# The last four row tiles' residual: four adding transfers instead of six, four tiles loaded and added on an engine

## The chip, the cores and the metric

One Trainium2 chip, all 8 cores. The time is the device time of the slowest core in microseconds, the median of several executions of one program.

## The reference, cut to what matters

A sandwich layer on x of shape (4, 2048, 2048), float32:

```python
x = x + layernorm(attn(layernorm(x), wq, wk, wv, wo))
x = x + layernorm(ffn(layernorm(x), gate_w, ..., down_w, down_scale))
# ffn: silu(h @ Wg.T) * (h @ Wu.T) @ Wd.T with W = (w - 128) * scale
```

The change touches only the last addition: the second line's "x +", where x is the result of the first line (the residual) and the other term is y, the layer norm of the down projection.

## The kernel before, in words

Each core owns 1024 rows of x (8 row tiles of 128) by 2048 columns. After the attention part the residual of each row tile is written to the output tensor `out` in HBM (L500) and leaves SBUF. The feed-forward part follows; its down projection is done in eight passes of Strassen-like products, seven by blocks and the last (`i = FULL`) in an order written out by hand, row group by row group, so that the row tiles finish one after another. All five engines have their own instruction list, written by hand, and wait for one another by semaphores.

The accumulators of the down projection fill SBUF: `c.acc` holds for each tile t and column quarter q a block of 128x512 float32, and the fourth quarter of tiles 4 to 7 lies apart in `c.acc3`. What is left free at that time is one block of 8 KB a partition at 192 KB. The tiles are finished in the order `TILES = [0, 4, 1, 5, 2, 6, 3, 7]`. For the n-th of them:

- GpSimd (`scale`, L695) and DVE (`scaled`, L1795) multiply the four quarters by the column scale; GpSimd also adds some products that ScalarE copied out of PSUM (`read`, L1285; `add`, L688);
- DVE takes the statistics (L1718, L1810) and ScalarE works out 1/std and -mean/std (`final`, L1092 to L1293);
- n < NACC = 6: ScalarE normalises in place (L1304 and, for tiles 4 to 7, L1307), and GpSimd issues a DMA with `accum_op=add` from the accumulator to `out` (`accumulate`, L704, and L707 for the quarter that lies apart). HBM's old value is the residual. These DMAs are on the software queue, in order;
- n = 6, 7: SP has loaded the residual back into SBUF (`c.xr[n - 6]`, L537), the first before the last pass and the second once the first adding transfer has landed (it goes into tile 0's accumulator). ScalarE adds -mean/std to it in halves of 1024 columns (L1300), DVE computes acc * rstd + xr (L1823, L1826, L1828), and SP stores each half (L542) on the hardware queue.

SP's list ends with waits for all adding transfers (L545) and all stores (L546). Then each engine drains and all five meet at a barrier (L167), at which GpSimd collects the others.

In GpSimd's list the last row group's work stands in this order: `add(7)`, `add(8)`, `accumulate(3)`, `add(9)`, `accumulate(4)`, `add(10)`, `accumulate(5)`.

Of the kernel before, what the change touches and what calls it, by code (L numbers as in the profile page):

```python
# [13 lines left out]
OP = mybir.AluOpType  # L14
ACT = mybir.ActivationFunctionType
# [5 lines left out]
KB = 1024  # L21

NX = 16
NP = 8
# [19 lines left out]
HS = 40  # L44
STORED = list(range(11)) + [15]
NSP = len(STORED)
NACC = 6

# [56 lines left out]
class Chain:  # L107
# [9 lines left out]
    def wait(self):  # L117
# [9 lines left out]
zp_rdy b_rdy w_z w_prep prod copied c_pool c_dve  # L127
zp_act zp_dve t_rdy s_rdy dn rd
l1 l2 l3_ l4 l5 l6 l7 rd_s1 rd_s2 sum_y sum_z2 rd_act pool_add sum_s4
y_pool y_dve y_mv y_rstd y_nmr y_fin xr_done out_add  # L130
self_dve self_act self_pool""".split()
GROUPS = [("x_in", XS), ("wk_in", 4), ("wv_in", 4), ("wq_in", 2), ("q_in", 2), ("xo_in", 2), ("x2_st", 2), ("xt_in", 2), ("l3_in", 2),
          ("wc_in", 2), ("w_in", WB),
          ("hs_st", NSP), ("wd_in", 8), ("h_in", 4), ("dq_in", 2), ("xr_in", 2), ("ac_st", NACC)]
Sems = namedtuple("Sems", SEMS + [n for n, _ in GROUPS])


def build_nc():
    nc = bass.Bass("TRN2", target_bir_lowering=False)
    c = Ctx()  # L140
# [26 lines left out]
    with ExitStack() as top:  # L167
# [12 lines left out]
        def vf(off, cols, parts=128):  # L180
            return slab[0:parts, off // 2:off // 2 + 2 * cols].bitcast(F32)
# [59 lines left out]
                "T4": vb(136 * KB, 4096)}  # L241
        c.stage = [vf((152 + 2 * i) * KB, 512) for i in range(2)]
        c.dsc_b = [vf((184 + 4 * i) * KB, 1024) for i in range(2)]
        c.xr = [vf(192 * KB, 2048).rearrange("p (q r) -> p q r", q=4),
                c.acc.rearrange("p (u r) -> p u r", r=512)[:, 0:25:8]]

        c.pview = lambda i, first, dist, n: vb((184 + 2 * i) * KB + 2 * first, n * dist).rearrange(
            "p (a r) -> p a r", a=n)[:, :, 0:64]
# [93 lines left out]
def acc(c, q, t, n=1):  # L342

    if q == 3 and t >= 4:
        return c.acc3[:, (t - 4) * 512:(t - 4 + n) * 512]
    return c.acc[:, (q * 8 + t) * 512:(q * 8 + t + n) * 512]


def acc_rows(c, t):

    nq = 4 if t < 4 else 3
    return nq, c.acc.rearrange("p (u r) -> p u r", r=512)[:, t:t + 8 * nq - 7:8]
# [72 lines left out]
TILES = [0, 4, 1, 5, 2, 6, 3, 7]  # L425
# [15 lines left out]
def sp_program(c, e):  # L441
    s = c.s

    def xt(t):

        e.wait_ge(s.ln_done, t + 1)

        e.wait_ge(s.v_mm, t - FS + 1)
        if t >= NK + FS:
            e.wait_ge(s.own_cp, t - NK - FS + 1)  # L450
        e.dma_start_transpose(out=c.fm[t % FS].rearrange("p (d o) -> p d o", d=16),
                              in_=c.l1[t % 2]).then_inc(s.xt_in[t % 2], 16)

    for t in range(NX):
        if t == XS:

            e.wait_ge(s.wk_in[2], 16)
        if t == NK:

            e.wait_ge(s.wv_in[2], 16)  # L460
        if t >= XS:
            e.wait_ge(s.ln_done, t - XS + 1)
        e.dma_start(out=c.xt[t % XS], in_=c.xb[t * 128:(t + 1) * 128, :]).then_inc(s.x_in[t % XS], 16)
        if t == 0:
            e.dma_start(out=c.eye_f[:], in_=c.eye).then_inc(s.eye_in, 16)
        if t == XS:
            e.dma_start(out=c.kcos_s, in_=c.kcos).then_inc(s.const_in, 16)
            e.dma_start(out=c.ksin_s, in_=c.ksin).then_inc(s.const_in, 16)
        if t == NK:
            e.dma_start(out=c.kT[64:65, :], in_=c.ones).then_inc(s.ones_in, 16)  # L470
            e.dma_start(out=c.qcos_s[:], in_=c.qcos).then_inc(s.const_in, 16)
            e.dma_start(out=c.qsin_s[:], in_=c.qsin).then_inc(s.const_in, 16)
            e.dma_start(out=c.mask_s[:], in_=c.mask).then_inc(s.const_in, 16)
        if t - XS >= NK:
            xt(t - XS)
    for t in range(NX - XS, NX):
        xt(t)


    for g in range(NG):  # L480
        if g >= 2:

            e.wait_ge(s.s_mm, 36 * (g - 1))
        elif g == 0:

            e.wait_ge(s.own_cp, NX - NK)
        for hf in range(2):
            e.wait_ge(s.q_rot, g * 2 + hf + 1)
            e.dma_start_transpose(out=c.qT128[g % 2][:, hf * 2048:(hf + 1) * 2048].rearrange("p (a t) -> p a t", a=16),
                                  in_=c.qrot[g][:, hf].rearrange("p h t r -> p (h t r)")).then_inc(s.q_in[hf], 16)  # L490


    for hf in range(2):
        e.wait_ge(s.q_in[hf], 16 * NG)
    e.dma_start(out=c.xo[0], in_=c.xown[0:128, :]).then_inc(s.xo_in[0], 16)
    e.wait_ge(s.pv_mm, NST)
    e.dma_start(out=c.xo[1], in_=c.xown[128:256, :]).then_inc(s.xo_in[1], 16)
    for p in range(NP):
        e.wait_ge(s.x2_add, p + 1)
        e.dma_start(out=c.out[p * 128:(p + 1) * 128, :], in_=c.ap[p % 2]).then_inc(s.x2_st[p % 2], 16)  # L500
        if p + 2 < NP:
            e.dma_start(out=c.xo[p % 2], in_=c.xown[(p + 2) * 128:(p + 3) * 128, :]).then_inc(s.xo_in[p % 2], 16)

        e.wait_ge(s.l3_done, p + 1)
        e.dma_start_transpose(out=c.ln3.rearrange("p (d o) -> p d o", d=16)[:, :, p * 128:(p + 1) * 128],
                              in_=c.l3[p % 2]).then_inc(s.l3_in[p % 2], 16)


    for n, unit in enumerate(STORED):
        e.wait_ge(s.h_done, 8 * (unit + 1))  # L510
        at = (unit % 10) * 4096
        rows = c.hslot[:, at:at + 4096].rearrange("p (b t) -> p b t", b=4)
        for r in range(2):
            e.dma_start(out=c.hscr[n, r].rearrange("p (b t) -> p b t", b=4),
                        in_=rows[:, :, r * 512:(r + 1) * 512]).then_inc(s.hs_st[n], 16)


    for u in range(1, 4):
        for n, name in enumerate(QUARTERS):

            e.wait_ge(s.dn, 14 * (2 * u - 1) + 2 * n + 2)
            r, k = {"A11": (0, 0), "S3": (1, 0), "A22": (1, 1), "A12": (0, 1)}[name]
            for x in range(2):
                at = STORED.index(UNIT_SETS[u][2 * k + x])
                e.wait_ge(s.hs_st[at], 32)
                e.dma_start(out=token_block(c, u, name)[:, 4 * x:4 * x + 4, :],
                            in_=c.hscr[at, r].rearrange("p (b t) -> p b t", b=4)).then_inc(s.h_in[n], 16)

    for k in range(2):
        e.dma_start(out=c.dsc_b[k], in_=c.dsc[:, k * 1024:(k + 1) * 1024].partition_broadcast(128)).then_inc(s.dq_in[k], 16)  # L530
    for k in range(2):
        e.wait_ge(s.x2_st[k], 4 * 16)
    for n in range(NP - NACC):
        t = TILES[NACC + n]
        if n:
            e.wait_ge(s.ac_st[0], 16)
        e.dma_start(out=c.xr[n], in_=c.out[t * 128:(t + 1) * 128, :].rearrange("p (q r) -> p q r", q=4)).then_inc(s.xr_in[n], 16)  # L537
    for n in range(NP - NACC):
        t = TILES[NACC + n]
        for hf in range(2):  # L540
            e.wait_ge(s.out_add, 2 * n + hf + 1)
            e.dma_start(out=c.out[t * 128:(t + 1) * 128, hf * 1024:(hf + 1) * 1024].rearrange("p (q r) -> p q r", q=2),  # L542
                        in_=c.xr[n][:, 2 * hf:2 * hf + 2]).then_inc(s.out_st, 16)
    for n in range(NACC):
        e.wait_ge(s.ac_st[n], 16 if TILES[n] < 4 else 32)  # L545
    e.wait_ge(s.out_st, 4 * 16)  # L546

# [2 lines left out]
def pool_program(c, e):  # L552
# [162 lines left out]
    for g in range(1, 4):  # L715
        add(3 * g - 2)
        add(3 * g - 1)
        if g >= 2:
            accumulate(2 * g - 3)
        add(3 * g)  # L720
        accumulate(2 * g - 2)
    add(10)
    accumulate(5)

# [359 lines left out]
def act_program(c, e):  # L1086
# [200 lines left out]
    def final(n):  # L1287
# [5 lines left out]
        e.activation(out=c.nmr[:, k:k + 1], in_=c.negm[:, k:k + 1], func=ACT.Identity,  # L1293
                     bias=0.0, scale=c.rstd[:, k:k + 1]).then_inc(s.y_nmr, 1)
        e.wait_ge(s.y_nmr, n + 1)
        if n >= NACC:
            e.wait_ge(s.xr_in[n - NACC], 16)
            for hf in range(2):
                half = c.xr[n - NACC][:, 2 * hf:2 * hf + 2]
                e.activation(out=half, in_=half, func=ACT.Identity, bias=c.nmr[:, k:k + 1],  # L1300
                             scale=1.0).then_inc(s.xr_done, 1)
            return
# [25 lines left out]
def dve_program(c, e):  # L1328
# [485 lines left out]

    def residual(n):

        t, k, x = TILES[n], n % 2, n - NACC
        nq, rows = acc_rows(c, t)
        for hf in range(2):
            e.wait_ge(s.xr_done, 2 * x + hf + 1)  # L1820
            half = c.xr[x][:, 2 * hf:2 * hf + 2]
            if nq == 4 or hf == 0:
                ins = e.scalar_tensor_tensor(out=half, in0=rows[:, 2 * hf:2 * hf + 2], scalar=c.rstd[:, k:k + 1],  # L1823
                                             in1=half, op0=OP.mult, op1=OP.add)
            else:
                e.scalar_tensor_tensor(out=half[:, 0], in0=rows[:, 2], scalar=c.rstd[:, k:k + 1],  # L1826
                                       in1=half[:, 0], op0=OP.mult, op1=OP.add)
                ins = e.scalar_tensor_tensor(out=half[:, 1], in0=acc(c, 3, t), scalar=c.rstd[:, k:k + 1],  # L1828
                                             in1=half[:, 1], op0=OP.mult, op1=OP.add)
            ins.then_inc(s.out_add, 1)  # L1830

    for g in range(4):
        last_read(g, "s1")
# [123 lines left out]
```

## Time and profile before

| | us |
|---|---|
| time, median of 3 runs | 1875.97 (1875.07 to 1876.04) |
| the profiled execution's own time | 1872.51 |
| its span (first to last instruction), slowest core (core 1) | 1871.0 |
| spans of the eight cores | 1856.5 to 1871.0 |
| TensorE busy (core 1) | 1772.6 (95%) |
| VectorE (DVE), ScalarE (ACT), GpSimd (POOL) busy | 1201.0, 1044.7, 570.1 |

The profiled execution lies 3.5 us under the median of the timed ones, and 1.5 us of its time is outside the span. All times of rows are us from the start of their core's span, and each core has its own start, so times of two cores can't be laid beside each other as one clock. In the rows "POOL" is GpSimd, "SP" the queue of SyncE; a DMA's engine is the one that issues it, and its duration is that of the issue, while the time to landing stands in a line of its own. GB/s of a window is what the core's 16 DMA engines moved, each transfer counted once (an adding transfer too).

### The profile page before, as it was taken

The page shows a single profiled execution, that of the slowest core. Times are in us where ns is not written, and L with a number is a line of the kernel's source. Part 1 is how long each engine was busy: PE and PEld are TensorE (multiplying, and loading weights), DVE is VectorE, ACT ScalarE, POOL GpSimd, SP SyncE. Part 2 cuts the span into 40 slices and gives each one's busy share as a digit, 9 for nine tenths or more (in the row PEclk, how much of TensorE's full clock was granted, in tenths as well). Part 3 has the DMA queues.
Part 4 walks back from the last instruction along what each step waited for, and adds up shares of the span by engine and source line. Part 5 has one row for each costly group of instructions (what it writes and reads, how often), then busy time and mean ns, then how long its engine had stood idle before and what let it go on. Part 6 is the DMA issues. An engine that isn't in the chain of part 4 may idle for free.

```text
span 1871.0 us, 28698 instructions; the slowest of 8 cores (1856.5 to 1871.0 us)
## 1 busy us (share of the span) xinstructions
PE 1772.6 (95%) x9188; PEld 871.0 (47%) x9188; DVE 1201.0 (64%) x1802; ACT 1044.7 (56%) x1201; POOL 570.1 (30%) x773
## 2 busy tenths in 40 slices
PE   4899999999989999999999999999999999999993
PEld 2345666666534444444444444444444444444441
DVE  5786887888647875555555555555556756575684
ACT  3452888888972136666666666666664333231333
POOL 1010333333330004444444444444444000000272
PEclk9999999999999999999999999999999999999997
DMA  9872323334196645556666555554457585756728
GB/s 206 203 186 55 58 46 69 69 69 69 46 159 192 183 99 103 106 108 113 113 113 111 105 109 108 110 90 91 91 90 117 109 180 90 164 106 147 169 30 173
DMA packets 135042, 213.06 MB, mean 114 GB/s; under 512 B 78033, under 2 KB 96849, under 8 KB 128881
## 3 DMA queue, kind: packets, MB, share of 16 engines
q0 software_dynamic: 34096, 128.01, 40.8%
q1 hardware_dynamic: 100802, 83.22, 16.2%
q8 instruction: 79, 1.29, 0.3%
q14 instruction: 65, 0.53, 0.1%
HBM read 285.13 MB, written 29.36 MB: 168 GB/s over the span
## 4 chain that ended last, share of the span: by engine, by line
PE 84%; DMA 6%; ACT 3%; issue 3%; DVE 3%; POOL 0%; DVEq 0%; ACTq 0%; SPq 0%; POOLq 0%
PE ps L976 40%; PE ps L1008 17%; PE ps L894 6%; PE ps L854 6%; PE ps L874 5%; PE ps L811 4%; PE ps L763 3%; DMA slab<-hscr 3%; ACT slab L1178 2%; PE ps L750 2%; DMA slab<-xb 1%; DMA slab<-wk_p 1%; DMA slab<-wv_p 1%; PE ps L921 0%; PE ps L772 0%
## 5 line engine op out<-in xcount | busy, mean ns | idle before, releaser
L976 PE MATMUL ps<-slab 128*128 128x512 bf16 x3472 | 749.9, 379 | 1.6 <-ACT slab L1233 1.6
L976 PEld LDWEIGHTS ps<-slab 128*128 128x128 bf16 x3472 | 339.6, 98 | 411.7 <-issue 2.6
L1008 PE MATMUL ps<-slab 128*128 128x512 bf16 x1792 | 389.4, 380 | 6.1 <-DVE slab L1712 2.3
L1233 ACT COPY slab<-ps 128x512 f32<-128x512 f32 x310 | 180.2, 585 | 215.2 <-PE ps L976 214.4
L1178 ACT ACTIVATE slab<-ps 128x1024 bf16<-128x1024 f32 (+1 forms) x288 | 274.6, 976 | 40.2 <-PE ps L854 36.5
L1008 PEld LDWEIGHTS ps<-slab 128*128 128x128 bf16 x1792 | 175.4, 98 | 219.9 <-issue 11.2
L1225 ACT ACTIVATE slab<-slab,qt 128x2048 bf16<-128x2048 bf16 x124 | 241.6, 1995 | 53.8 <-DMA slab<-wg_p 33.6
L1276 ACT ACTIVATE slab<-slab,qt 128x4096 bf16<-128x4096 bf16 x28 | 103.9, 3710 | 238.0 <-DMA slab<-wd_p 238.0
L598 POOL TENSOR_TENSOR slab<-slab,mask_s 128x128 bf16<-128x128 bf16 (+1 forms) x320 | 120.8, 388 | 265.7 <-ACT slab L1178 264.4
L1577 DVE TENSOR_TENSOR slab<-ps,slab 128x512 f32<-128x512 f32 x62 | 42.9, 691 | 217.8 <-PE ps L976 208.5
L854 PE MATMUL ps<-slab 65*128 65x512 bf16 (+7 forms) x768 | 165.3, 316 | 17.3 <-ACT slab L1178 16.8
L1714 DVE TENSOR_TENSOR slab<-ps,slab 128x1024 f32<-128x1024 f32 x82 | 100.3, 1223 | 103.9 <-PE ps L1008 102.8
L874 PE MATMUL ps<-slab 128*128 128x512 bf16 (+7 forms) x768 | 165.0, 316 | 1.3 <-POOL slab L598 1.2
L639 POOL TENSOR_TENSOR slab<-slab 128x512 f32<-128x512 f32 x62 | 109.6, 1768 | 168.4 <-ACT slab L1233 168.3
L811 PE MATMUL ps<-slab 128*128 128x256 bf16 x1024 | 147.5, 272 | 4.7 <-DVE qt L1376 4.7
L651 POOL DMA_DIRECT2D slab<-wd_p x64 | 34.4, 543 | 300.0 <-PE ps L1008 191.3
L1484 DVE RECIPROCAL slab<-ps 64x512 f32<-64x512 f32 x32 | 107.4, 3355 | 8.2 <-PE ps L874 7.1
L811 PEld LDWEIGHTS ps<-slab 128*128 128x128 bf16 x1024 | 93.8, 97 | 40.6 <-issue 6.0
L642 POOL TENSOR_TENSOR slab<-slab 128x512 f32<-128x512 f32 x62 | 79.1, 1276 | 108.5 <-ACT slab L1233 108.5
L894 PE MATMUL ps<-slab 128*128 128x512 bf16 x512 | 110.7, 379 | 0.0
L854 PEld LDWEIGHTS ps<-slab 65*128 65x128 bf16 x768 | 68.8, 97 | 60.0 <-issue 36.7
L874 PEld LDWEIGHTS ps<-slab 128*128 128x128 bf16 x768 | 66.4, 97 | 53.8 <-issue 3.3
(136 smaller groups left out, 1808.0 us busy)
## 6 DMA issues: line engine op xcount, KB each, us to landing
slab<-wg_p POOLq DMA_DIRECT2D x64, 512.0 KB, 8.2
slab<-wu_p POOLq DMA_DIRECT2D x64, 512.0 KB, 7.9
slab<-wd_p POOLq DMA_DIRECT2D x64, 512.0 KB, 10.1
slab<-xb SPq DMA_DIRECT2D x16, 1024.0 KB, 7.3
hscr<-slab SPq DMA_DIRECT2D x24, 512.0 KB, 10.6
slab<-hscr SPq DMA_DIRECT2D x24, 512.0 KB, 20.8
slab<-wq_p POOLq DMA_DIRECT2D x8, 1024.0 KB, 9.0
slab<-xown SPq DMA_DIRECT2D x8, 1024.0 KB, 7.6
```

Of the source, the lines that this page charges most:

```text
L598: ins = e.tensor_tensor(out=view, in0=view, in1=c.mask_s[:, None, :].broadcast_to((128, n, 64)), op=OP.mult)
L639: own.inc(e.tensor_tensor(out=cp[3], in0=cp[3], in1=cp[4], op=OP.add))
L811: ins = e.matmul(bank(c, q_bank(g, p))[:, 0:256], c.xown_t[:, dm * 1024 + p * 128:dm * 1024 + (p + 1) * 128], c.wq[g % 2][:, dm * 256:(dm ...
L854: ins = e.matmul(bank(c, 2 * (i % 2) + b)[:, off:off + n], c.kT[:, g * 2048 + cc * 128:g * 2048 + (cc + 1) * 128], c.qT[g % 2][:, at:at + ...
L874: ins = e.matmul(bank(c, 4 + ch)[:, q0 - ch * 512:q0 - ch * 512 + n], c.v[:, vcol:vcol + 128], c.p[i % PS][:, b * 512 + off:b * 512 + off ...
L894: return e.matmul(bank(c, (p * 4 + j) % 6), c.attT[:, dm * 1024 + p * 128:dm * 1024 + (p + 1) * 128], c.wo[j][:, dm * 512:(dm + 1) * 512], ...
L976: ins = e.matmul(bank(c, chain_bank(n, name)), weight(n, wn)[:, k * 128:(k + 1) * 128], tokens(tn, k), start=(k == 0 and m not in AFTER), ...
L1008: ins = e.matmul(dst, token_block(c, i // 2, an)[:, k, a * 128:(a + 1) * 128], weight_block(c, i, bn)[:, k * 512:(k + 1) * 512], start=(k ...
L1178: e.activation(out=c.p[i % PS][:, c0:c1], in_=bank(c, 2 * (i % 2), 2)[:, c0:c1], func=ACT.Exp, bias=0.0, scale=1.0).then_inc(s.exp_done, 1)
L1225: e.activation(out=w, in_=w, func=ACT.Identity, bias=c.zpv, scale=1.0).then_inc(s.w_z, 1)
L1233: e.copy(out=c.cp[n % 2][m], in_=bank(c, chain_bank(n, PRODUCTS[m][0]))).then_inc(s.copied, 1)
L1484: own.inc(e.reciprocal(out=c.rden[nr:nr + 64, 0:512], in_=bank(c, 4)[dr:dr + 64, :]))
```

## The change

`NACC` goes from 6 to 4. Tiles n = 0 to 3 keep the adding transfer. Tiles n = 4 to 7 get their residual back into SBUF, in two halves of 1024 columns each, into four places: n = 4 into the block at 192 KB; n = 5 into 156 KB (at once) and 184 KB (once GpSimd is through with the column scale that lies there); n = 6 into tile 0's accumulator after its adding transfer has landed; n = 7 into tile 4's accumulator after both of its adding transfers have landed.

For n = 4 and 5 ScalarE normalises the accumulator in place, in halves, and GpSimd adds the residual to each half (four instructions of 128x1024 at the end of its list, after `add(10)`). For n = 6 and 7 ScalarE and DVE do as before, DVE now in two instructions a tile also for tile 7. SP stores all eight halves in the order of n, each when its addition is done, and waits for eight stores at the end instead of four.

```diff
--- before.py
+++ after.py
@@ -44,7 +44,7 @@
 HS = 40
 STORED = list(range(11)) + [15]
 NSP = len(STORED)
-NACC = 6
+NACC = 4
 
 
 
@@ -127,11 +127,11 @@
 zp_rdy b_rdy w_z w_prep prod copied c_pool c_dve
 zp_act zp_dve t_rdy s_rdy dn rd
 l1 l2 l3_ l4 l5 l6 l7 rd_s1 rd_s2 sum_y sum_z2 rd_act pool_add sum_s4
-y_pool y_dve y_mv y_rstd y_nmr y_fin xr_done out_add
+y_pool y_dve y_mv y_rstd y_nmr y_fin xr_done out_add p_add
 self_dve self_act self_pool""".split()
 GROUPS = [("x_in", XS), ("wk_in", 4), ("wv_in", 4), ("wq_in", 2), ("q_in", 2), ("xo_in", 2), ("x2_st", 2), ("xt_in", 2), ("l3_in", 2),
           ("wc_in", 2), ("w_in", WB),
-          ("hs_st", NSP), ("wd_in", 8), ("h_in", 4), ("dq_in", 2), ("xr_in", 2), ("ac_st", NACC)]
+          ("hs_st", NSP), ("wd_in", 8), ("h_in", 4), ("dq_in", 2), ("xr_in", 4), ("ac_st", NACC)]
 Sems = namedtuple("Sems", SEMS + [n for n, _ in GROUPS])
 
 
@@ -241,8 +241,10 @@
                 "T4": vb(136 * KB, 4096)}
         c.stage = [vf((152 + 2 * i) * KB, 512) for i in range(2)]
         c.dsc_b = [vf((184 + 4 * i) * KB, 1024) for i in range(2)]
-        c.xr = [vf(192 * KB, 2048).rearrange("p (q r) -> p q r", q=4),
-                c.acc.rearrange("p (u r) -> p u r", r=512)[:, 0:25:8]]
+        pair = lambda off: vf(off, 1024).rearrange("p (q r) -> p q r", q=2)
+        c.all = vf(0, 51200)
+        c.xr = [[pair(192 * KB), pair(196 * KB)], [pair(156 * KB), pair(184 * KB)],
+                [acc_half(c, 0, hf) for hf in range(2)], [acc_half(c, 4, hf) for hf in range(2)]]
 
         c.pview = lambda i, first, dist, n: vb((184 + 2 * i) * KB + 2 * first, n * dist).rearrange(
             "p (a r) -> p a r", a=n)[:, :, 0:64]
@@ -344,6 +346,14 @@
     if q == 3 and t >= 4:
         return c.acc3[:, (t - 4) * 512:(t - 4 + n) * 512]
     return c.acc[:, (q * 8 + t) * 512:(q * 8 + t + n) * 512]
+
+
+def acc_half(c, t, hf):
+
+    if t >= 4 and hf:
+        at = (16 + t) * 512
+        return c.all[:, at:at + 28672].rearrange("p (q r) -> p q r", q=2)[:, :, 0:512]
+    return c.acc.rearrange("p (u r) -> p u r", r=512)[:, 16 * hf + t:16 * hf + t + 9:8]
 
 
 def acc_rows(c, t):
@@ -532,18 +542,22 @@
         e.wait_ge(s.x2_st[k], 4 * 16)
     for n in range(NP - NACC):
         t = TILES[NACC + n]
-        if n:
-            e.wait_ge(s.ac_st[0], 16)
-        e.dma_start(out=c.xr[n], in_=c.out[t * 128:(t + 1) * 128, :].rearrange("p (q r) -> p q r", q=4)).then_inc(s.xr_in[n], 16)
+        for hf in range(2):
+            if n == 1 and hf:
+                e.wait_ge(s.y_pool, 2 * NP)
+            elif n >= 2 and not hf:
+                e.wait_ge(s.ac_st[n - 2], 16 if n == 2 else 32)
+            e.dma_start(out=c.xr[n][hf], in_=c.out[t * 128:(t + 1) * 128, hf * 1024:(hf + 1) * 1024].rearrange(
+                "p (q r) -> p q r", q=2)).then_inc(s.xr_in[n], 16)
     for n in range(NP - NACC):
         t = TILES[NACC + n]
         for hf in range(2):
-            e.wait_ge(s.out_add, 2 * n + hf + 1)
+            e.wait_ge(s.p_add if n < 2 else s.out_add, 2 * (n % 2) + hf + 1)
             e.dma_start(out=c.out[t * 128:(t + 1) * 128, hf * 1024:(hf + 1) * 1024].rearrange("p (q r) -> p q r", q=2),
-                        in_=c.xr[n][:, 2 * hf:2 * hf + 2]).then_inc(s.out_st, 16)
+                        in_=c.xr[n][hf]).then_inc(s.out_st, 16)
     for n in range(NACC):
         e.wait_ge(s.ac_st[n], 16 if TILES[n] < 4 else 32)
-    e.wait_ge(s.out_st, 4 * 16)
+    e.wait_ge(s.out_st, 8 * 16)
 
 
 
@@ -718,9 +732,15 @@
         if g >= 2:
             accumulate(2 * g - 3)
         add(3 * g)
-        accumulate(2 * g - 2)
+        if g < 3:
+            accumulate(2 * g - 2)
     add(10)
-    accumulate(5)
+    for n in range(2):
+        e.wait_ge(s.xr_in[n], 32)
+        for hf in range(2):
+            e.wait_ge(s.y_fin, NACC + 2 * n + hf + 1)
+            e.tensor_tensor(out=c.xr[n][hf], in0=c.xr[n][hf], in1=acc_half(c, TILES[NACC + n], hf),
+                            op=OP.add).then_inc(s.p_add, 1)
 
 
 
@@ -1293,10 +1313,16 @@
         e.activation(out=c.nmr[:, k:k + 1], in_=c.negm[:, k:k + 1], func=ACT.Identity,
                      bias=0.0, scale=c.rstd[:, k:k + 1]).then_inc(s.y_nmr, 1)
         e.wait_ge(s.y_nmr, n + 1)
-        if n >= NACC:
-            e.wait_ge(s.xr_in[n - NACC], 16)
+        if n in (4, 5):
             for hf in range(2):
-                half = c.xr[n - NACC][:, 2 * hf:2 * hf + 2]
+                half = acc_half(c, t, hf)
+                e.activation(out=half, in_=half, func=ACT.Identity, bias=c.nmr[:, k:k + 1],
+                             scale=c.rstd[:, k:k + 1]).then_inc(s.y_fin, 1)
+            return
+        if n >= 6:
+            e.wait_ge(s.xr_in[n - NACC], 32)
+            for hf in range(2):
+                half = c.xr[n - NACC][hf]
                 e.activation(out=half, in_=half, func=ACT.Identity, bias=c.nmr[:, k:k + 1],
                              scale=1.0).then_inc(s.xr_done, 1)
             return
@@ -1814,20 +1840,12 @@
 
     def residual(n):
 
-        t, k, x = TILES[n], n % 2, n - NACC
-        nq, rows = acc_rows(c, t)
+        t, k = TILES[n], n % 2
         for hf in range(2):
-            e.wait_ge(s.xr_done, 2 * x + hf + 1)
-            half = c.xr[x][:, 2 * hf:2 * hf + 2]
-            if nq == 4 or hf == 0:
-                ins = e.scalar_tensor_tensor(out=half, in0=rows[:, 2 * hf:2 * hf + 2], scalar=c.rstd[:, k:k + 1],
-                                             in1=half, op0=OP.mult, op1=OP.add)
-            else:
-                e.scalar_tensor_tensor(out=half[:, 0], in0=rows[:, 2], scalar=c.rstd[:, k:k + 1],
-                                       in1=half[:, 0], op0=OP.mult, op1=OP.add)
-                ins = e.scalar_tensor_tensor(out=half[:, 1], in0=acc(c, 3, t), scalar=c.rstd[:, k:k + 1],
-                                             in1=half[:, 1], op0=OP.mult, op1=OP.add)
-            ins.then_inc(s.out_add, 1)
+            e.wait_ge(s.xr_done, 2 * (n - 6) + hf + 1)
+            half = c.xr[n - NACC][hf]
+            e.scalar_tensor_tensor(out=half, in0=acc_half(c, t, hf), scalar=c.rstd[:, k:k + 1],
+                                   in1=half, op0=OP.mult, op1=OP.add).then_inc(s.out_add, 1)
 
     for g in range(4):
         last_read(g, "s1")
```

## Rows read from the trace of the kernel before

**Rows 1.** The page's head: the span, and those of the eight cores.
```profile
span 1871.0 us, 28698 instructions; the slowest of 8 cores (1856.5 to 1871.0 us)
```
**Rows 2.** Closing barrier (L167), core 1: durations in ns, first start in us.
```profile
L167 POOLq DRAIN  x1: 26242/26242/26242, 1844.5 to 1844.5; - x1
...
L167 SPq DRAIN  x1: 13/13/13, 1867.3 to 1867.3; - x1
```
**Rows 3.** The last adding transfer (L707), core 1, 1840 to 1872 us.
```profile
L707 POOL DMA_DIRECT2D out<-slab x1: 1454/1454/1454, 1844.9 to 1844.9; - x1
...
DMA to landing us min/median/max: 22.3/22.3/22.3
```
**Rows 4.** Barrier and last adding transfer of core 0.
```profile
L167 POOLq DRAIN  x1: 20256/20256/20256, 1836.0 to 1836.0; - x1
L167 SPq DRAIN  x1: 13/13/13, 1855.6 to 1855.6; - x1
L707 POOL DMA_DIRECT2D out<-slab x1: 1452/1452/1452, 1836.4 to 1836.4; - x1
DMA to landing us min/median/max: 16.3/16.3/16.3
```
**Rows 5.** The four stores of the last two tiles (L542), core 1.
```profile
L542 SPq DMA_DIRECT2D out<-slab x4: 344/360/394, 1847.6 to 1851.5; - x4
...
DMA to landing us min/median/max: 7.3/9.7/13.7
```
**Rows 6.** Windows: us, busy by engine, PEclk, DMA share, GB/s; core 1.
```profile
1800.00:1812.00 12.00, 12.00 (x58) 5.40 (x56) 10.29 (x19) 4.65 (x7) 5.04 (x5) 1.00 0.01 2
1810.00:1836.00 26.00, 26.00 (x122) 11.78 (x121) 20.33 (x38) 15.58 (x25) 14.49 (x13) 1.00 0.92 143
1816.00:1819.00 3.00, 3.00 (x16) 1.37 (x14) 2.23 (x6) 2.91 (x6) 0.59 (x1) 1.00 1.13 208
1838.00:1842.00 4.00, 0.26 (x2) 0.00 (x0) 3.79 (x8) 1.85 (x4) 0.43 (x1) 1.00 1.08 133
```
**Rows 7.** Windows of core 0: a load alone, then stores alone.
```profile
1813.00:1815.00 2.00, 2.00 (x11) 0.90 (x10) 1.26 (x3) 0.30 (x1) 2.00 (x3) 1.00 0.98 313
...
1851.00:1853.00 2.00, 0.00 (x0) 0.00 (x0) 0.00 (x0) 0.00 (x0) 0.00 (x0) 0.50 1.05 317
```
**Rows 8.** The second tile's adding transfers, core 1, 1819 to 1821 us.
```profile
L707 POOL DMA_DIRECT2D out<-slab x1: 1465/1465/1465, 1820.4 to 1820.4; - x1
...
DMA to landing us min/median/max: 9.1/12.4/15.7
```
**Rows 9.** The load at 1821.2 us (L537), core 1.
```profile
L537 SPq DMA_DIRECT2D slab<-out x1: 575/575/575, 1821.2 to 1821.2; - x1
...
DMA to landing us min/median/max: 21.1/21.1/21.1
```
**Rows 10.** Timeline of core 1: start us, us, what [idle before].
```profile
1836.12 2.31 POOL L688 TENSOR_TENSOR slab<-slab 128x512 f32<-128x512 f32 x1
...
1840.93 0.68 DVE L1795 TENSOR_TENSOR slab<-slab 128x512 f32<-128x512 f32 x1
...
1844.33 2.19 ACT L1300 ACTIVATE slab<-slab,nmr 128x1024 f32<-128x1024 f32 x2
...
1846.25 3.83 DVE L1823 SCALAR_TENSOR_TENSOR slab<-slab,rstd 128x1024 f32<-128x1024 f32 x3
```
**Rows 11.** GpSimd's 128x512 subtraction (L642), all: busy us, mean ns.
```profile
L642 POOL TENSOR_TENSOR slab<-slab 128x512 f32<-128x512 f32 x62 | 79.1, 1276 | 108.5 <-ACT slab L1233 108.5
```
**Rows 12.** Timeline, core 1: GpSimd and DVE meeting, at 1218 and 1795 us.
```profile
1217.61 0.68 DVE L1565 TENSOR_TENSOR slab<-slab 128x1024 bf16<-128x1024 bf16 x1
1218.00 1.42 POOL L639 TENSOR_TENSOR slab<-slab 128x512 f32<-128x512 f32 x1 [2.96 <-ACT slab L1233]
1218.21 1.76 DVE L1566 TENSOR_TENSOR slab<-slab 128x1024 bf16<-128x1024 bf16 x1
...
1795.46 3.31 POOL L688 TENSOR_TENSOR slab<-slab 128x512 f32<-128x512 f32 x1
```

## The prediction

> **What bounds the kernel now.** The change lies in the last 70 us, so I read there. The page's head gives the slowest core's span, 1871.0 us, over a spread of 14.5 us between cores [rows 1]; I take that core (core 1), and core 0, the fastest, beside it.
>
> Next the lines of the closing barrier. Computing is over long before the end: SP issues the last store at 1851.5 [rows 5], and nothing but transfers is left for 19 us. SP itself drains at 1867.3, when its last wait is met, but GpSimd's drain runs from 1844.5 for 26.2 us, to 1870.7, and the span ends 0.3 us later [rows 2]. What GpSimd waits for shows in its last adding transfer: issued at 1844.9, landed 22.3 us later, at 1867.2, 3.5 us before the drain ends [rows 3]. Core 0 tells the two possible causes apart. There the last adding transfer lands at 1836.4 + 16.3 = 1852.7 and the drain ends at 1836.0 + 20.3 = 1856.3, again 3.6 us later, though SP is not ready before 1855.6 [rows 4]. So the end is the last adding transfer's landing, plus 3.5 us of GpSimd's drain, plus the barrier. The last store lands earlier, at 1851.5 + 13.7 = 1865.2 [rows 5], and adds nothing.
>
> Why are landings so late? In 1810 to 1836 the DMA engines are 92% busy, after standing idle (0.01) in 1800 to 1812 [rows 6]. One megabyte is 1.05 MB of bytes here. An adding transfer alone moves 208 GB/s [rows 6], so a tile takes 5.0 us; a load moves 313 and a store 317 [rows 7], so 3.3 us each. In 1838 to 1842 adding transfers move only 133 GB/s at full DMA share [rows 6]. The tail is thus a queue of bytes.
>
> **The change, part by part.**
>
> *Work of the DMA engines.* I count from 1836, up to where both kernels do nearly the same. From 1810 to 1836, 26 us x 143 GB/s = 3.72 MB were moved [rows 6], 1.05 of them the load, so 2.67 MB are additions. Before, 6.29 - 2.67 = 3.62 MB of additions remain, 17.4 us at 208, and two stored tiles (2.10 MB at 317), 6.6 us: 24.0 us, 1860.0. Really the stores landed 5.2 us after that and the additions 7.2 us after. The slow stretch explains 8 us x (1 - 133/208) = 2.9 us of it, if it lasts 8 us; the rest is start-up and the slowest of the 16 engines. After, 4.19 - 2.67 = 1.52 MB of additions remain (7.3 us), one more load (3.3 us) and four stored tiles (4.19 MB, 13.2 us): 23.8 us, 1859.8. **The DMA work after 1836 is the same to 0.2 us.** What is taken away, two tiles' additions, comes back as a load and two more stores. The other two loads lie free: the first place's load is the one of before, the second place's first half is issued right behind it, ahead of the last pass, and its second half once GpSimd has scaled its last block, at about 1800, where the DMA is idle [rows 6]. I cost these at 0; without the idle stretch the later half would cost 1.7 us.
>
> *The end's own price.* After, the last adding transfer is n = 3's, issued at about 1833 and landed by 1851 or so; GpSimd's 3.5 us then run beside the stores and vanish. The end is the last store's landing plus SP's waits and the barrier. Its price no row isolates: from below 0.3 us (the drain's end to the span's, core 1), from above 0.9 us (core 0: 1855.6 to 1856.5, partly GpSimd's [rows 1, 4]). I take 0.3, since SP's own drain takes 13 ns [rows 2].
>
> *When does the last store land?* With the stores' excess of before (5.2 us) at 1859.8 + 5.2 = 1865.0; with the additions' (7.2) at 1867.0. If fewer additions also shorten the slow stretch, at 1862. I take 1865.0: it is the stores' own row, and the last megabytes are now all stores. End 1865.3, against 1871.0: **5.7 us less**.
>
> *GpSimd.* It loses two tiles' issues, which stood before `add(10)` and after it. `add(10)` ended at 1838.4 [rows 10]. Then four additions of 128x1024. No row shows this size: from below 2 x 1.28 us [rows 11] less an overhead, from above 2 x 3.31 = 6.6 us, what a 128x512 takes when DVE keeps it out [rows 12]. I take 2.6 us, as DVE here has short instructions. Halves 1 and 2 end at 1841.0 and 1843.6; half 3 is ready by then, half 4 at about 1843.1, so they end at 1846.2 and 1848.8. Their four stores are issued ahead of DVE's, and SP's list is in order: DVE's first store waits behind the fourth, 1.2 us more than its 1847.6 of before. DMA backlog covers that.
>
> *DVE.* A GpSimd addition and a DVE instruction with both inputs in SBUF shut each other out: at 1218.21 DVE takes 1.76 us for what took 0.68 just before, and ends with GpSimd's release at 1219.4 plus its own 0.6 [rows 12]. Two places are hit: tile 7's scaling at 1840.93 falls into half 2, up to 2.6 us late, and the residual additions from 1846.25 [rows 10] meet halves 3 and 4, up to 2.6 more. The last store is then issued at 1854 to 1857 in place of 1851.5. Alone it needs 0.52 MB / 317 = 1.7 us, and bytes are queued until 1863 anyway: 0 in the sum. Tile 7 in two instructions in place of three saves about 0.2 us, hidden as well.
>
> The Trainium skill (page "SBUF — State Buffer", section "Who interferes with whom") says that a DVE instruction with two SBUF inputs contends with a GpSimd instruction that reads SBUF, and that the one that came second blocks fully. The trace agrees, with the 1.76 us. By it the DVE chain slips the same 2.6 to 5 us, and the sum stays.
>
> *ScalarE.* Two halves of 1.10 us [rows 10] replace one pass of about the same length twice: 0.
>
> *The last residual.* It is loaded once tile 4's adding transfers have landed: 1820.4 + 15.7 = 1836.1 [rows 8]. The load of before took 21.1 us beside the additions [rows 9]. Sharing half and half with 1.05 MB of additions at 133 GB/s it takes 15.8 us, landing at 1852; as slow as before, 1857.2. It is wanted at 1847.5 (ScalarE's second pair follows the first by 3.2 us). From its landing: 1.1 us ScalarE, 2.6 us DVE, 1.7 us store, so 1857.4 to 1862.6, under 1865.0. Hidden, from a landing at 1859.6 on it is not.
>
> **The sum.** 1871.0 - 5.7 = 1865.3 span; the profiled execution's own 1872.5 gives 1866.8; the median of the runs shown is 3.5 us above that execution, and nothing in the change touches this: 1875.97 - 5.7 = 1870.3.
>
> **Rivals.**
>
> *The tail stays (no change).* The slowest DMA engine's lag stays 7.2 us, or the last load lands after 1859.6: the last store at 1867.0 to 1868, end with 0.9 us at 1868 to 1869, gain 2 to 3: 1873.5. For it: the additions' row, and that the load is chained behind a transfer. Against: stores landed 2 us before additions.
>
> *Contention goes (faster still).* If the 133 GB/s comes from many additions at once, four instead of six leave it sooner: last store at 1861 to 1862, 1867. Against: stores and loads use the same memory.
>
> *GpSimd's additions become the bound (slower).* Place: the four 128x1024 additions. At 6.6 us each the fourth ends at 1838.4 + 26.5 = 1864.9; behind it five halves (2.62 MB, 8.3 us) wait in SP's order: 1873.2, end 1873.5, 2.5 us more than before, 1878.5. It decides from 4.6 us each on (fourth by 1856.7) and loses from 6.0 us. For it: the 3.31 us row. Against: that row stands beside 3 us long DVE instructions, while here DVE's are 0.7 to 1.3 us.
>
> *The drain costs its 3.5 us whatever the transfers do.* Then it would end at 1848.8 + 3.5 = 1852.3, still hidden.
>
> **How the numbers follow.** 0.2% is 3.75 us, what a measurement of this kernel can tell from no change. Forecast 0.55, its own range 1868 to 1872.5; no change 0.24; faster still 0.11; slower 0.10. Of the forecast's 0.55 some 0.02 falls within 0.2%. Faster 0.64, same 0.26, slower 0.10. The range 1866.5 to 1875 leaves out the slow rival, half of the fastest and the worst of no change.
>
> **What would show it.** GpSimd's drain ending well before SP's; the span ending 0.3 to 0.9 us after the last store's landing; that landing near 1865 on a core whose last products are at the same time; DMA share at 1 from 1836 to 1860; GpSimd additions of about 2.6 us; DVE's scaling at 1841 blocked up to 2.6 us and no later end for it. Wrong if: the last load lands after 1859.6, the additions take over 4.6 us, or an idle DMA stretch opens before 1860.

## The result, and the profile after

The changed kernel takes 1866.93 us (median of 5; 1865.74 to 1867.95) against 1876.0 for the one before, run beside it, ratio 0.9952, 95% interval 0.9941 to 0.9963: **9.0 us faster, between 7 and 11**. Some executions of every kernel (one of the five of the kernel before, at 1940 us) are slower, with a lower granted clock on the cores of a die, and the ratios and medians given here leave them out. The forecast was 1870.3, 5.7 us faster: right in sign and just inside the wide range of 1866.5 to 1875, but outside the 1868 to 1872.5 that the forecast gave itself, because its largest term, the DMA work, was sized wrong.

The slowest core of the profiled execution is core 5 (span 1866.4 us, the execution's own time 1867.95). This is the page's head, and the closing barrier of the same core (durations in ns, first start in us), to set beside [rows 1] and [rows 2]:

```profile
span 1866.4 us, 28715 instructions; the slowest of 8 cores (1854.8 to 1866.4 us)
...
L167 POOLq DRAIN  x1: 11603/11603/11603, 1848.9 to 1848.9; - x1
...
L167 SPq DRAIN  x1: 13/13/13, 1866.2 to 1866.2; - x1
```

GpSimd's drain now ends at 1848.9 + 11.6 = 1860.5, and SP's at 1866.2 is the last, 0.2 us before the end. In [rows 2] it was the other way round, with SP ready 3.4 us before GpSimd.

The eight stores (L556), the last two loads (L550) and the last adding transfer (L721) of that core, against [rows 5], [rows 9] and [rows 3]:

```profile
L556 SPq DMA_DIRECT2D out<-slab x8: 332/364/383, 1845.7 to 1859.5; - x8
...
DMA to landing us min/median/max: 4.9/6.4/9.4
...
L550 SPq DMA_DIRECT2D slab<-out x2: 368/644/919, 1839.5 to 1840.0; - x2
...
DMA to landing us min/median/max: 11.8/13.7/15.7
...
L721 POOL DMA_DIRECT2D out<-slab x1: 1418/1418/1418, 1838.7 to 1838.7; - x1
...
DMA to landing us min/median/max: 18.4/18.4/18.4
```

The last adding transfer lands at 1838.7 + 18.4 = 1857.1, and the 3.4 us of drain behind it run beside the stores. The late load of tile 7's residual lands at 1840.0 + 15.7 = 1855.7.

How much DMA time did the tail take? The queue table gives packets, MB and each queue's share of the 16 DMA engines. From the first adding transfer to the end, the kernel before, core 1, 1810 to 1871 us:

```profile
q0 software_dynamic: 3216, 6.29, 69.1%
q1 hardware_dynamic: 1360, 3.15, 17.1%
```

and the changed kernel, core 5, 1815 to 1866 us:

```profile
q0 software_dynamic: 2144, 4.19, 54.9%
q1 hardware_dynamic: 2752, 6.29, 36.5%
```

Share times window length is the time of the queue's packets, spread over the 16 DMA engines; I call it DMA time. Packets of one engine can overlap a little, so the share can pass 1. Before: 0.691 x 61 = 42.2 us for six tiles of additions (7.0 us each), and 10.4 us for three plain transfers of a tile (3.5 each). After: 28.0 us for four (7.0 each), and 18.6 us for six plain ones (3.1 each). Together 52.6 before, 46.6 after: 6.0 us less, though more bytes are moved. These are the slowest cores of two executions; the table below has the same sums for all cores, and there the saving is 4 to 6 us.

Windows of the changed kernel, core 5 (us, busy by engine, PEclk, DMA share, GB/s), against [rows 6] and [rows 7]:

```profile
1843.00:1851.00 8.00, 0.74 (x4) 0.13 (x2) 7.57 (x13) 4.00 (x9) 8.00 (x5) 0.69 1.10 259
1851.00:1862.00 11.00, 0.00 (x0) 0.00 (x0) 6.71 (x8) 5.13 (x7) 2.03 (x1) 0.50 1.04 368
...
1858.00:1862.00 4.00, 0.00 (x0) 0.00 (x0) 1.45 (x2) 0.00 (x0) 0.00 (x0) 0.50 1.01 394
```

The DMA engines stay full until 1862, and once only stores are left they move 394 GB/s, not the 317 of [rows 7].

Cores start at different speeds long before the tail, so comparing the slowest core of one execution with that of another mixes this in: TensorE ended at 1838.3 in core 1 before and at 1843.7 in core 5 after, and that is in a part that the change doesn't touch. What compares is the **tail**, from the end of TensorE's last matmul to the span's end (on core 1 before, 1871.0 - 1838.3 = 32.7 us). I took it from the trace of each of the eight cores, and with it the time from the last landing of any transfer to the end and the DMA time from the first adding transfer on. "Late four" are the cores with the longest spans. All in us; the differences below are taken before rounding.

| kernel | tail, mean of 8 cores | late four | last landing to end, mean / late four | DMA time, additions + plain, mean | late four |
|---|---|---|---|---|---|
| before | 28.7 | 30.2 | 2.4 / 3.3 | 41.2 + 9.9 = 51.1 | 41.3 + 9.7 = 51.0 |
| changed, first profile | 22.6 | 21.4 | 0.3 / 0.3 | 26.4 + 20.8 = 47.2 | 27.0 + 19.0 = 46.0 |
| changed, second profile (last experiment) | 21.3 | 20.3 | 0.3 / 0.3 | 25.6 + 20.6 = 46.2 | 26.1 + 19.0 = 45.1 |

So the tail is 6 to 7 us shorter on average and 9 to 10 on the late cores, which set the time. Of these 9 to 10, 3.1 us are the end's own price, and 5.8 to 6.9 us an earlier last landing, against 5.0 to 5.9 us less DMA time. On average over the cores it is 2.1 us of price and 3.9 to 4.9 us of DMA time. An addition took 6.9 us before and 6.6 and 6.4 in the two profiles of the changed kernel (mean of the cores), a plain transfer of a tile 3.3, 3.5 and 3.4.

### The profile page after: what moved, and what is told of

Its sections match the earlier page's. It is cut to its first block, busy times and chain, and to the rows that moved or that the text cites. A ratio compares the mean times of both kernels' runs of the same rounds, so it can differ in the third digit from the quotient of the medians.

```text
span 1866.4 us, 28715 instructions; the slowest of 8 cores (1854.8 to 1866.4 us)
## 1 busy us (share of the span) xinstructions
PE 1777.6 (95%) x9188; PEld 872.8 (47%) x9188; DVE 1195.4 (64%) x1801; ACT 1043.7 (56%) x1202; POOL 577.6 (31%) x774
## 4 chain that ended last, share of the span: by engine, by line
PE 85%; DMA 6%; ACT 3%; issue 3%; DVE 2%; POOL 0%; DVEq 0%; ACTq 0%; SPq 0%; POOLq 0%
PE ps L996 40%; PE ps L1028 17%; PE ps L914 6%; PE ps L874 6%; PE ps L894 5%; PE ps L831 4%; PE ps L783 3%; ACT slab L1198 2%; PE ps L770 2%; DMA slab<-xb 1%; DMA slab<-hscr 1%; DMA slab<-out 1%; DMA slab<-wk_p 1%; DMA slab<-wv_p 1%; DMA out<-slab 1%
## 5 line engine op out<-in xcount | busy, mean ns | idle before, releaser
L1245 ACT ACTIVATE slab<-slab,qt 128x2048 bf16<-128x2048 bf16 x124 | 241.5, 1997 | 13.8 <-DMA slab<-wg_p 10.4
L874 PE MATMUL ps<-slab 65*128 65x512 bf16 (+7 forms) x768 | 165.7, 317 | 17.3 <-ACT slab L1198 16.8
L831 PEld LDWEIGHTS ps<-slab 128*128 128x128 bf16 x1024 | 94.3, 98 | 40.9 <-issue 5.8
```

The lines of the kernel that those rows point to most:

```text
L831: ins = e.matmul(bank(c, q_bank(g, p))[:, 0:256], c.xown_t[:, dm * 1024 + p * 128:dm * 1024 + (p + 1) * 128], c.wq[g % 2][:, dm * 256:(dm ...
L874: ins = e.matmul(bank(c, 2 * (i % 2) + b)[:, off:off + n], c.kT[:, g * 2048 + cc * 128:g * 2048 + (cc + 1) * 128], c.qT[g % 2][:, at:at + ...
L1245: e.activation(out=w, in_=w, func=ACT.Identity, bias=c.zpv, scale=1.0).then_inc(s.w_z, 1)
```

## The experiments

Each was timed beside the kernel before on the same chip, on which that kernel took some 1872 us. Ratios are of this kind; differences in us are taken from them, from medians or from tails.

**Six plain transfers.** The kernel before, without `accum_op=add`:

```diff
-                    in_=rows, accum_op=OP.add).then_inc(s.ac_st[n], 16)
+                    in_=rows).then_inc(s.ac_st[n], 16)
```
(and the same for the quarter that lies apart)

> The kernel before, with all six adding transfers turned into plain ones on the same software queue (the residual is left out of these six tiles). Bytes theory (the tail is a queue of bytes at each kind's own rate, 208 GB/s adding, 317 plain, and the 133 GB/s stretch belongs to something else): the 3.6 MB after 1836 us take 6 us less, 1870. Contention theory (the slow stretch comes from adding transfers of several cores at once): also the 2.9 us of the slow stretch and the slowest engine's lag go, 1865 to 1867. Both keep GpSimd's drain of 3.5 us at the end if it belongs to the software queue and not to adding.

Measured: ratio 0.9933 (0.9913 to 0.9952), 12.5 us faster. Queue table of core 2, 1810 to 1857 us:

```profile
q0 software_dynamic: 1680, 6.29, 35.7%
q1 hardware_dynamic: 1360, 3.15, 18.2%
```

0.357 x 47 = 16.8 us for the same six tiles, 2.8 us each: an addition cost two and a half times as much DMA time. The tail is 15.9 us on average, and 15.8 to 16.2 on every core. So without additions the DMA backlog is gone: DVE ends 12.6 us after TensorE, and the last store lands 3.0 us later. The gain is more than either expectation had. Part of it is the end's own price: the last transfer to land is now one of SP's stores, 0.3 us before the end, and GpSimd's drain ends some 2 us earlier than that.

The plain packets are larger too, 4 KB where the adding ones have 2 KB (1680 packets for the same bytes as 3216), so the factor could lie in the packets. It doesn't. Two stretches with packets of 2 KB settle it, the adding ones of the kernel before in its quiet stretch (core 1, 1816 to 1820 us) and plain stores of the changed kernel (core 5, 1858 to 1862 us):

```profile
q0 software_dynamic: 407, 0.83, 113.2%
...
q1 hardware_dynamic: 733, 1.58, 101.2%
```

1.132 x 4 x 16 / 407 = 0.178 us for an adding packet, and 1.012 x 4 x 16 / 733 = 0.088 for a plain one (0.094 without the 49 tiny packets among them). A plain one of 4 KB took 0.175 in this run, on the software queue, about the same per byte, so neither the packet's size nor the queue makes the difference. Adding itself costs about twice a plain transfer. The rest of the factor comes from stretches in which adding packets are slower than 178 ns: their mean over the tail of the kernel before is 214.

**Adding transfers alone.** The kernel before, without the two loads and four stores of the last two tiles:

```diff
-        e.dma_start(out=c.xr[n], in_=c.out[...])...then_inc(s.xr_in[n], 16)
...
             e.wait_ge(s.out_add, 2 * n + hf + 1)
-            e.dma_start(out=c.out[...], in_=c.xr[n][:, 2 * hf:2 * hf + 2]).then_inc(s.out_st, 16)
```

> The kernel before without the two loads and the four stores of the last two tiles (they are left out of the output), so that six adding transfers are all that its DMA engines have in the tail. If an addition is slow because of the core's own other traffic, a tile's addition falls from 6.9 us of DMA time to the 5.0 us of the quiet stretch, and the last one lands 20 us after TensorE's end or less. If it is slow because other cores add at the same time, it stays above 6 us, DMA time of all six above 36 us. Time by the first 1864, by the second 1868.

Measured: ratio 0.9948 (0.9931 to 0.9965), 9.7 us faster. Core 4, 1810 to 1860 us:

```profile
q0 software_dynamic: 3216, 6.29, 81.0%
```

0.81 x 50 = 40.5 us, 6.8 us a tile (6.9 as the mean of the eight cores): practically what it was with loads and stores beside it. So the core's own other traffic isn't what makes an addition slow. The other two signs went the other way: the last addition landed 16.6 us after TensorE's end on average, as the first theory had it (20 or less), and the time of 1862 us is below both. They tell less, since the 9.9 us of plain transfers had gone from the same engines. In the quiet stretch of [rows 6] a tile took 1.05 / 0.208 x 1.13 = 5.7 us in the same unit. Packets of 2 KB took 178 ns there, and in this run, averaged over 3 us, between 178 and 311. The core's own traffic is the same in quiet and slow stretches, additions with full DMA engines, so what differs probably lies outside the core. Additions of other cores fit: six plain transfers had no slow stretches (packets of 174 ns on average, median 172), and slow stretches come mostly before TensorE's end on the late cores and after it on the early ones, whose TensorE ends some 8 us sooner from its own core's start. It isn't shown: the cores' clocks can't be laid over each other, and a run on fewer cores wasn't made.

**The last store on GpSimd's queue.** The changed kernel, with SP skipping the last store and GpSimd issuing it at the end of its list:

```diff
+            if n == 3 and hf:
+                continue
...
+    e.wait_ge(s.out_add, 4)
+    e.dma_start(out=c.out[t * 128:(t + 1) * 128, 1024:2048]..., in_=c.xr[3][1]).then_inc(s.last_st, 16)
```

> The changed kernel, with the very last of its eight stores issued by GpSimd (plain, on the software queue) in place of SP. Drain theory (GpSimd's closing drain ends 3.5 to 4.1 us after the last landing on its queue, adding or not): the span ends some 4 us after that landing instead of 0.6 us, so 3.4 us more than the changed kernel, 1870.3. Rival (those microseconds belong to adding transfers): no more than 0.5 us.

Measured: ratio 0.9976 (0.9965 to 0.9986), median 1866.3, against 0.9951 and 1863.6 of the changed kernel (last experiment): 2.6 us slower by the medians, 4.7 by the ratios. Its transfer (L749) and the barrier on core 1, span 1863.7 us:

```profile
L749 POOL DMA_DIRECT2D out<-slab x1: 782/782/782, 1854.5 to 1854.5; - x1
...
DMA to landing us min/median/max: 5.6/5.6/5.6
...
L167 POOLq DRAIN  x1: 9027/9027/9027, 1854.5 to 1854.5; - x1
...
L167 SPq DRAIN  x1: 13/13/13, 1860.1 to 1860.1; - x1
```

The store lands at 1860.1, SP is ready at the same time, and GpSimd drains until 1863.5, 3.4 us longer. The tail is 25.2 us, 3.3 above the mean of the two profiles of the changed kernel, and the last landing lies 3.5 us before the end instead of 0.3. **So the drain's price belongs to the software queue, adding or not**, and keeping that queue's last transfer off the end is worth 3 us.

**Without GpSimd's additions.** The changed kernel with the four `tensor_tensor` of L742 taken out and tiles 4 and 5 of the order stored from the accumulator; all loads stay:

```diff
-            e.tensor_tensor(out=c.xr[n][hf], in0=c.xr[n][hf], in1=acc_half(c, TILES[NACC + n], hf), op=OP.add)...
...
+            src = c.xr[n][hf] if n >= 2 else acc_half(c, t, hf)
```

> The changed kernel without GpSimd's four additions: all four residual loads stay, but n = 4 and 5 are stored without their residual, straight from the accumulator once normalised. Bytes theory (DMA engines bound the tail): DVE ends 1.5 us earlier and four stores are issued up to 5 us earlier, the end moves by less than 1 us: 1866 to 1867. Port rival (GpSimd's additions and DVE's waits for them are on the path): 1.5 to 3 us faster, 1864 to 1865.

Measured: ratio 0.9957 (0.9939 to 0.9975), tail 22.5 us: no gain, as the bytes theory had it. The additions and what DVE waits for them are there to see in the changed kernel, by line and shape (GpSimd's four additions took 2347 to 2801 ns), and in its timeline:

```profile
L742 POOL TENSOR_TENSOR slab<-slab 128x1024 f32<-128x1024 f32 x4 | 9.7, 2464 | 0.0
...
1843.31 9.72 POOL L742 TENSOR_TENSOR slab<-slab 128x1024 f32<-128x1024 f32 x4
...
1846.39 2.12 DVE L1821 TENSOR_TENSOR slab<-slab 128x512 f32<-128x512 f32 x1
```

DVE's scaling of tile 7 takes 2.12 us instead of the 0.68 of [rows 10]. DVE ends 14.4 us after TensorE on most cores instead of 13.1, and with the additions taken out at 13.0 to 13.2 on six of the eight. The backlog of the DMA engines hides it.

**Without the late load.** The changed kernel, n = 7 not loaded (its wait for tile 4's transfers stays; the tile's residual is missing):

```diff
+            if n == 3:
+                continue
```

> The changed kernel without the load of the last tile's residual (n = 7; the wait for tile 4's adding transfers stays, its output is wrong by the missing residual). Bytes theory: one load less on busy engines, 3.0 to 3.4 us faster, 1863.7. Rival (the load is hidden unless it holds up ScalarE, and then only 0.5 to 1.5 us): 1865.5 to 1866.9.

Measured: ratio 0.9941 (0.9924 to 0.9958), median 1860.3 where the changed kernel has 1863.6: 3.3 us less by the medians, 1.9 by the ratios. The tail is 18.3 us, within 0.3 on every core, and so 3.7 below the changed kernel's two profiles. Core 4, 1810 to 1858 us, and its barrier:

```profile
q0 software_dynamic: 2144, 4.19, 54.0%
q1 hardware_dynamic: 2208, 5.24, 31.3%
...
L167 POOLq DRAIN  x1: 10927/10927/10927, 1845.3 to 1845.3; - x1
...
L167 SPq DRAIN  x1: 13/13/13, 1857.9 to 1857.9; - x1
```

25.9 + 15.0 = 40.9 us of DMA time. That load costs about what its bytes cost, though ScalarE waits for it on two cores of the first profile (0.8 and 1.4 us) and on none of the second: what holds the tail is DMA work, not who waits for the load.

Two more things show here. The backlog is nearly used up: the last store lands 3.2 to 3.8 us after its issue, where it took 2.9 to 3.3 without any additions and 5.1 to 9.9 in the changed kernel. With less DMA work still, DVE's chain, 14.4 us behind TensorE, should set the end, as the 12.6 us do in the run with six plain transfers, and GpSimd's additions in it would no longer be hidden; no run tried that. And GpSimd's drain has a length of its own: the last adding transfer has landed at 1846.1, yet the drain ends at 1845.3 + 10.9 = 1856.2, only 1.7 us before SP's. It took 10.9 us on all eight cores here, and on 11 of 16 in the two profiles of the changed kernel.

**Six additions, no reload.** The kernel before, with the last tile's residual loaded early into 156 and 184 KB:

```diff
-                c.acc.rearrange("p (u r) -> p u r", r=512)[:, 0:25:8]]
+        c.xr = [[pair(192 * KB), pair(196 * KB)], [pair(156 * KB), pair(184 * KB)]]
```

> The kernel before with six adding transfers, but the last tile's residual is loaded into the two free blocks (156 and 184 KB) ahead of the tail, in place of tile 0's accumulator. Bytes theory: the 1.05 MB load beside the additions goes, 3.3 us less, and GpSimd's drain stays: 1872.7. Contention theory: the additions, unloaded, only meet those of the other cores more: 1874 to 1876.

Measured: ratio 0.9964 (0.9950 to 0.9977), 6.7 us faster, more than both. Core 7, 1812 to 1864 us, and its barrier:

```profile
q0 software_dynamic: 3216, 6.29, 80.7%
q1 hardware_dynamic: 576, 2.10, 10.1%
...
L167 POOLq DRAIN  x1: 15764/15764/15764, 1848.4 to 1848.4; - x1
L167 SPq DRAIN  x1: 13/13/13, 1863.3 to 1863.3; - x1
```

42.0 + 5.3 = 47.3 us of DMA time on this core; as the mean of the eight it is 42.1 + 5.7 = 47.8, 3.3 less than before, which is what the load costs. The other part of the gain is the end's own price. GpSimd's drain, to 1864.2, is still what ends last on this core, but on four of the eight the additions land so much earlier that SP's stores end last; the time from the last landing to the end falls from 2.4 to 0.6 us on average. Together that is 5.1 of the 5.8 us by which the tail is shorter (22.9 against 28.7). Loading this one tile ahead instead of inside the tail gives three quarters of what the whole change gives.

**Five additions**, twice. The changed kernel with one more adding transfer and only tile 0's accumulator reloaded:

```diff
-NACC = 4
+NACC = 5
...
-                [acc_half(c, 0, hf) for hf in range(2)], [acc_half(c, 4, hf) for hf in range(2)]]
+                [acc_half(c, 0, hf) for hf in range(2)]]
```

> The changed kernel with five adding transfers (n = 0 to 4); n = 5 in the block at 192 KB and added by GpSimd, n = 6 in the free halves, n = 7 reloaded into tile 0's accumulator. So one more addition, one reload and one store less. Bytes theory: 5.0 us in, 3.3 + 3.3 us out, 1.6 us faster than the changed kernel: 1865.3. Contention theory (an addition costs 7.9 us where several cores add): 1.3 us slower, 1868.2, or more when its landing is the last and brings GpSimd's drain back (1870).

Measured: ratio 0.9956 (0.9940 to 0.9972), tail 21.7 us: against the 0.9952 of the changed kernel neither 1.6 us faster nor 1.3 us slower, though the interval, 3 us to either side, could hide both.

> The changed kernel unaltered, beside the next one on one chip and against the same runs of the kernel before. Ratio 0.995 as in its first timing; in the trace the span ends 22 to 24 us after TensorE on average, on the late cores 21 to 22, GpSimd's drain some 5 us ahead of the end.

> Five adding transfers again (n = 0 to 4, one reload), to set it against the changed kernel directly. Its DMA time in the tail was 46.6 us a core against 47.2, and its tail 0.8 us shorter: 0.5 to 1 us faster than the changed kernel. Rival (port locks and the late load of the changed kernel cost more than they show in one trace): 2 us faster or more.

Measured together: the changed kernel 0.9951 (0.9937 to 0.9965), 1863.6 us; five additions 0.9948 (0.9934 to 0.9962), 1863.5 us, tail 21.9 (the changed kernel's is 21.3 here, somewhat under the 22 to 24 expected, with GpSimd's drain 5.1 us ahead of the end on average). They can't be told apart: neither the 0.5 to 1 us expected nor the rival's 2 us came out. Five additions, core 5, 1810 to 1862 us:

```profile
q0 software_dynamic: 2672, 5.24, 63.1%
q1 hardware_dynamic: 1664, 4.19, 23.3%
```

32.8 + 12.1 = 44.9 us; as the mean of the eight cores 33.2 + 13.4 = 46.6, between the 47.2 and 46.2 of the changed kernel's two profiles. An addition (6.6) costs what a reload and a store cost (2 x 3.4), so trading one for the other moves nothing. There is no better version among these.

## Why the prediction came out as it did

- **What bounds the tail: right.** A queue of bytes, then GpSimd's drain. The load left out and the additions left out showed both sides of it: while there is a backlog, DMA work moves the end and engine work doesn't.
- **The end's own price: right.** 3.8 us between the last landing and the end on core 1 (3.3 as the mean of the late four) became 0.3, and SP is last, as named. The test of it, one store put back on the software queue, brought back 3.3 us of tail. The drain itself was priced too low: it was given 3.5 us behind GpSimd's last addition, and it ended at least 6.8 us behind it (1853.0 and 1860.5 on core 5). That was still hidden.
- **"The DMA work after 1836 is the same to 0.2 us": wrong, and this is the mis-sized term.** I priced an addition at the quiet stretch's 208 GB/s, 5.0 us a tile, and a plain transfer at 3.3 (5.7 and 3.5 us of DMA time, at shares of 1.13 and 1.05). Over the whole tail an addition took 6.9 us before and 6.4 to 6.6 after, a plain transfer 3.3 to 3.5. On the two slowest cores two additions out are 14.1 us and three more plain ones 8.2 in; on the late four the sum falls by 5.0 to 5.9 us. The row that said so was among mine: 133 GB/s in 1838 to 1842 [rows 6]. I counted it as 2.9 us of delay equal for both kernels instead of as a price of each addition.
- **The last landing:** forecast from 1867.2 to 1865.0, 2.2 us earlier. Of these 2.2 only 0.2 came from DMA work; the other 2.0 came from giving the last store the lag of the stores (5.2 us) in place of the additions' (7.2), and no run isolates that. Against TensorE's end the landing came 5.8 us earlier on the late four in the same profile, about what their DMA time fell by. 3.1 + 5.8 = 8.9, near the measured 9.0; the second profile gives 10.0. That the time fell inside the stated range was in part luck: it cleared the lower end by 0.4 us.
- **GpSimd and DVE: right in size, one meeting too many.** 2.46 us an addition where 2.6 were taken; DVE's scaling shut out for 1.4 us (up to 2.6 forecast), the chain 1.3 us later, nothing of it in the time. The second meeting, up to 2.6 us more, didn't come: GpSimd's last addition ended at 1853.0 and DVE's residual additions began at 1853.2. The Trainium skill's rule of the shared port (page "SBUF — State Buffer", section "Who interferes with whom") holds here for two float32 inputs, as the 2.12 us show.
- **The late load:** its landing at 1855.7 lies between the 1852 and 1857 named, and short of 1859.6. But "hidden" was right only of its wait. Its bytes were in the sum at 3.3 us, and the run without it gave 1.9 to 3.7, by ratio, median or tail.
- **The rivals.** The faster one, contention, named 1867 at a chance of 0.11 and is where the time came out. Its mechanism is supported in part: additions have slow stretches, and with four of them each took 0.3 to 0.5 us less DMA time than with six, 1 to 2 us together. The larger part of the gain is that an addition costs twice a plain transfer, whoever else adds, and that one of the two that went was replaced by a load in idle time and a store. "No change" fell, as did the slower one (the additions would have had to take 4.6 us).

## What to carry to other kernels

A tail of transfers like this one is bounded by DMA time, so price each kind over the whole stretch (share of the engines times window, by queue) and not at its best moment, and do it on all cores, as the slowest two gave 6.0 us where the mean gave 3.9 to 4.9. A residual loaded ahead, while the DMA stands idle, added nothing to the tail, and that is where the gain is; reloaded inside the tail it cost, with its store, as much as the addition that it saved. Let the last transfers of a program go out on a queue whose engine doesn't have to drain it.

## What the runs showed of the hardware

- GpSimd's closing drain ended 3.4 to 3.7 us after the last landing on its software queue, for adding and for plain transfers, and the engines' barrier waits for it. Where that landing came early the drain still took 10.9 us from its start (changed kernel and the run without the late load), ending up to 11.5 us after the landing.
- A 2 KB packet took 178 ns adding (in a quiet stretch) and about 90 ns plain; a plain one of 4 KB took 175.
- Adding one tile (1.05 MB) took 5.7 us of DMA time when quiet and 6.4 to 7.0 us on average with eight cores adding; the same tile plain on the same queue 2.8.
- Stores alone reached 394 GB/s at the end of the changed kernel, 317 in the kernel before.
